# Biases and a mask put into PSUM by identity products, and the last FFN's ends cut into 128-column pieces

## Chip, cores and metric

One Trainium2 chip; the kernel runs on all 8 cores. Each core takes 8 of 64 images through the whole network with its own copy of the weights, and no core waits for another. The metric is the device time of the slowest core in microseconds: 179.21 us before the change (median of three runs, 178.94 to 179.46).

## What is computed

A small vision tower in fp32. Per image: a patch tokenizer with local and global attention gives 5 tokens of 256 channels; then four layers, each an attention-like part and an FFN part, each `h = layernorm(h + part(h))`. The parts that the change touches, besides one line of the tokenizer:

```
# second attention (16 heads of 64), 5 tokens per image, causal with a soft penalty
scores = 1/8 * q @ k^T  + (-50) * causal
attn = softmax(scores) ; out = (attn @ v) @ Wr

# coupling, three cycles; gelu is the exact one
out = x
repeat 3 times:
    h  = gelu(out @ w1 + b1)        # 256 -> 256
    h  = gelu(h @ w2 + b2)          # 256 -> 128
    h  = gelu(h @ w3 + b3)          # 128 -> 64
    tf = sigmoid(h @ w4 + b4)       # 64 -> 1
    coupling = 0.1 + range * (0.7*gf + 0.3*tf - 0.5) * 2
    out = out + coupling * twist(out)
# gf: a second small net (gc) on the mean over an image's tokens, once

# last FFN: hidden width 1024, weights ternary with a scale per column
h = silu((x@w1)*s1) * ((x@w2)*s2)
h = gelu((h@h1)*sh1) ; h = gelu((h@h2)*sh2)
out = (h@w3)*s3
```

## The kernel before

Per core there are N = 40 tokens (8 images of 5) and 128 partitions. In most parts channels lie on partitions, 256 channels as two tiles of 40 columns. In the last FFN the tokens lie on partitions instead, in two groups of 64 (40 used): each group computes one half of the 1024 hidden columns, so the result of one layer is 128 x 512, kept as two chunks of 256 columns. Between two layers TensorE transposes a chunk in two tiles of 128 columns, VectorE copies it out of PSUM, and it becomes the stationary operand of the next layer.

Every engine has its own instruction queue, written out by hand in the order of the stages, and waits on counting semaphores (`S.given(name, times)`: the times-th signal of that name). `SHARED` at the top lists which signals share a semaphore and in which order they come. Nothing is planned automatically; the order of the text is the order of the queue. An fp32 product is two passes of TensorE, so one product shows as two matmul records.

`keep_warm(n, bank)` (line 389) issues n bf16 products of 128 x 512 zeros into a bank that nobody needs. They stand at places where TensorE would wait.

*Tokenizer* (TensorE, line 530). Between the class query's product (`gq`) and the wait for the normalised tokens `lon` stand two fillers.

*Second attention.* TensorE turns `q2r` and `k2r` (lines 779 and 784), issues one filler into bank 2 (786) and computes the scores of 8 head pairs into banks 2 and 3 (794). VectorE adds the mask `attmask` while it copies the scores to SBUF (1379, one operation per bank), takes the maximum per row (1382) and subtracts it (1384); ScalarE takes the exponential (1748).

*Coupling.* `first layer`: the products of cn1 are made once, before the cycles, since later inputs are linear in two fixed products `p0` and `q0`. ScalarE applies Gelu with the bias `cn_b1` in two halves (1771, the bias is one value per partition and differs between the two tiles), TensorE takes each half as it comes (`second`, 852), ScalarE Gelu with `cn_b2` out of bank 5 (1777), TensorE `third` (859), ScalarE Gelu with `cn_b3` out of bank 6 (1782), TensorE `fourth` (862), ScalarE Tanh with half of `cn_b4` out of bank 7 (1791; the sigmoid is made of it). VectorE then mixes `coup`, `p0` and `q0` to the next cycle's input `pre0` or `pre1`. Fillers stand between the layers (868 to 885). The product helper `wide` (428) writes three copies of the 40 columns side by side.

*Last FFN.* TensorE's order is w1 chunk 0, the statistics of the norm (`squares`, 436), w1 chunk 1, w2 chunk 0, w2 chunk 1, transposes of chunk 0, then `hidden` twice and w3. The norm is not applied to the input: its root `root_tok` is a scale of ScalarE's Silu (1822) and of VectorE's gate (1567). The Silu table is loaded (`table`, 1602) after the root. At the other end the last chunk of the second hidden layer goes through scaling (1559), Gelu (1828), two transposes (934), one copy (1554) and the second half of the w3 products (978).

## Time and profile before

| what | value |
|---|---|
| median of three runs | 179.21 us |
| profiled execution, its own time | 179.71 us |
| its span on the slowest core (core 1) | 177.9 us |
| spans of the eight cores | 175.4 to 177.9 us |
| PE, PEld busy | 168.3 us (95%), 111.9 us (63%) |
| DVE, ACT, POOL busy | 77.3 us (43%), 62.2 us (35%), 4.6 us (3%) |
| chain that ended last | PE 79%, DVE 8%, ACT 5%, DMA 4%, issue 3% |
| largest group | L392, 141 fillers, 38.7 us |

PE, PEld, DVE, ACT, POOL and SP are TensorE's matmuls, its weight loads, VectorE, ScalarE, GpSimd and SyncE. Times in the trace count from the start of the span of core 1 unless another core is named. PE's 95% include the fillers and the modelled tail of each matmul, so it does not say how much useful work there is; what a stage is worth is read from its own stretch of the timeline. Transfers are over by about 116 us, before the coupling and the last FFN begin.

### The profile page before, as it was taken

How to read it: one execution, taken by the hardware profiler on the slowest of the kernel's cores; microseconds unless marked ns; L12 is line 12 of the kernel's file. 1: busy time of each engine (PE TensorE's matmuls, PEld its weight loads, DVE VectorE, ACT ScalarE, POOL GpSimd, SP SyncE). 2: the span in 40 equal slices, each digit the busy share in tenths (PEclk: the TensorE clock that was granted, in tenths of full speed). 3: DMA queues.
4: the chain of work that ended last, by engine and by line, in shares of the span. 5: the costliest groups of instructions: out<-in, count | busy, mean ns of one | idle time of the engine just before them, and what ended most of it. 6: DMA issues, size and time to landing. Idle time of an engine off the chain costs nothing.

```text
span 177.9 us, 3027 instructions; the slowest of 8 cores (175.4 to 177.9 us)
## 1 busy us (share of the span) xinstructions
PE 168.3 (95%) x1221; PEld 111.9 (63%) x1221; DVE 77.3 (43%) x256; ACT 62.2 (35%) x154; POOL 4.6 (3%) x19
## 2 busy tenths in 40 slices
PE   7999999999999999999999998999999999799971
PEld 2667797978667744466666562685549867465640
DVE  0056763235897275430563347043454922422122
ACT  2046214287331062352082333154343724500031
POOL 6000000000000000000000200000000000000000
PEclk9999999699999999999999999999999999999999
DMA  5999999999999989999999998100000000000000
GB/s 149 239 314 331 347 355 315 369 333 344 344 381 346 351 285 335 342 332 354 330 356 352 342 319 314 71 0 4 0 0 0 4 0 0 0 6 0 0 0 9
DMA packets 3715, 36.79 MB, mean 207 GB/s; under 512 B 558, under 2 KB 726, under 8 KB 1782
## 3 DMA queue, kind: packets, MB, share of 16 engines
q1 hardware_dynamic: 3702, 36.61, 61.1%
q8 instruction: 9, 0.15, 0.3%
q14 instruction: 4, 0.03, 0.1%
HBM read 36.57 MB, written 0.04 MB: 206 GB/s over the span
## 4 chain that ended last, share of the span: by engine, by line
PE 79%; DVE 8%; ACT 5%; DMA 4%; issue 3%; SPq 1%; DVEq 0%; ACTq 0%
PE bank L392 14%; PE bank L410 9%; PE bank L948 8%; PE bank L655 6%; PE bank L432 5%; DMA WL<-in_first 4%; PE bank L671 3%; PE bank L594 3%; PE bank L600 2%; PE bank L506 2%; PE bank L456 2%; PE bank L934 1%; PE bank L471 1%; PE bank L978 1%; PE bank L514 1%
## 5 line engine op out<-in xcount | busy, mean ns | idle before, releaser
L392 PE MATMUL bank<-filler 128*128 128x512 bf16 x141 | 38.7, 392 | 1.3 <-POOL filler L1840 1.3
L392 PEld LDWEIGHTS bank<-filler 128*128 128x128 bf16 x141 | 13.1, 107 | 12.3 <-issue 3.3
L1602 ACT ACT_TABLE_LOAD x12 | 15.4, 1283 | 0.9 <-PEq L2023 0.7
L948 PE MATMUL bank<-BIG,SCR 128*64 128x256 f32 x128 | 14.9, 383 | 0.6 <-DVE SCR L1554 0.6
L948 PEld LDWEIGHTS bank<-BIG,SCR 128*64 128x64 f32 x128 | 9.0, 137 | 5.2 <-issue 1.5
L655 PE MATMUL bank<-BIG,Z 128*64 128x384 f32 x64 | 10.9, 489 | 0.0
L410 PE MATMUL bank<-WF,TOK 128*128 128x128 f32 x48 | 7.5, 308 | 0.3 <-DVE WF L1048 0.2
L410 PEld LDWEIGHTS bank<-WF,TOK 128*128 128x128 f32 x48 | 6.7, 215 | 1.6 <-DVE WF L1048 0.7
L655 PEld LDWEIGHTS bank<-BIG,Z 128*64 128x64 f32 x64 | 4.4, 137 | 5.1 <-issue 4.8
L1828 ACT ACTIVATE SCR<-SCR 128x256 f32<-128x256 f32 x4 | 1.7, 417 | 15.4 <-DVE SCR L1559 15.4
L471 PE MATMUL bank<-WL 128*128 128x288 f32 (+1 forms) x20 | 6.4, 477 | 0.3 <-DMA WL<-in_first 0.3
L1613 ACT ACTIVATE SQ<-Z 128x80 f32<-128x80 f32 x6 | 1.6, 270 | 14.1 <-DVE Z L1221 6.8
L471 PEld LDWEIGHTS bank<-WL 128*128 128x128 f32 (+1 forms) x20 | 4.4, 231 | 2.5 <-DMA WL<-in_first 1.3
L1606 ACT ACTIVATE ST<-bank,SM 128x41 f32<-128x41 f32 (+1 forms) x8 | 2.3, 293 | 10.5 <-PE bank L432 9.8
L671 PE MATMUL bank<-BIG,SCR 128*64 128x256 f32 x48 | 5.8, 385 | 0.0
L1554 DVE COPY SCR<-bank 128x256 f32<-128x256 f32 x6 | 2.5, 425 | 7.5 <-PE bank L934 7.5
L410 PE MATMUL bank<-Z,MAM 128*128 128x128 f32 x48 | 5.8, 277 | 0.0
L600 PEld LDWEIGHTS bank<-WF,SCR 128*128 128x128 f32 x40 | 5.1, 191 | 1.1 <-issue 0.7
L410 PEld LDWEIGHTS bank<-Z,MAM 128*128 128x128 f32 x48 | 5.5, 192 | 0.1
L1004 DVE TENSOR_TENSOR Z<-bank,H 128x80 f32<-128x80 f32 x4 | 1.0, 242 | 10.5 <-PE bank L448 7.1
L600 PE MATMUL bank<-WF,SCR 128*128 128x8 f32 x40 | 5.0, 251 | 0.0
L432 PE MATMUL bank<-SQ,SM 128*128 128x120 f32 x28 | 4.9, 299 | 0.0
(369 smaller groups left out, 281.8 us busy)
## 6 DMA issues: line engine op xcount, KB each, us to landing
BIG<-in_w_exp SPq DMA_DIRECT2D x4, 2304.0 KB, 35.8
BIG<-in_w_fh SPq DMA_DIRECT2D x3, 2304.0 KB, 24.8
WL<-in_w_l SPq DMA_DIRECT2D x1, 4096.0 KB, 57.1
MAM<-in_w_l SPq DMA_DIRECT2D x1, 2192.0 KB, 25.8
MAM<-in_w_mam SPq DMA_DIRECT2D x1, 2176.0 KB, 19.5
TOK<-in_w_f SPq DMA_DIRECT2D x1, 2048.0 KB, 36.6
WF<-in_w_f SPq DMA_DIRECT2D x1, 1729.0 KB, 20.1
TOK<-in_w_tok SPq DMA_DIRECT2D x1, 1536.0 KB, 14.6
```

The costliest lines, as they stand in the source:

```text
L392: pe.matmul(BANK[bank], filler[:, 0:P], filler[:, :], start=True, stop=True)
L410: ins = pe.matmul(out, w[:, k, (at + i) * P:(at + i + 1) * P], over(x[:, k], times), start=(k == 0 and not onto), stop=(k == CT - 1), skip ...
L432: ins = pe.matmul(out[rows], w(k), over(x(k), times), start=(k == 0), stop=(k == kt - 1))
L456: ins = pe.matmul(out[g * G:(g + 1) * G, 0:n], x[k], w[:, k, at[g]:at[g] + n], start=(start and k == 0), stop=(stop and k == kt - 1))
L471: ins = pe.matmul(BANK[m][:, 0:NP], conv_in[0:r, k, m * P:(m + 1) * P], conv_in[0:r, k, C:], start=(k == 0), stop=(k == KCT - 1))
L506: ins = pe.matmul(BANK[4 + m][:, 0:NP], w["la_wkv"][:, k, m * P:(m + 1) * P], pen[:, k], start=(k == 0), stop=(k == CT - 1))
L594: ins = pe.matmul(BANK[bank + half][:, side * HALF_DI:(side + 1) * HALF_DI], at_step[r, t], x[r], start=True, stop=True)
L600: ins = pe.matmul(tokens(BANK[1][:, m * N:(m + 1) * N])[:, :, t], hs[t][:, m * P:(m + 1) * P], tokens(c_own)[:, :, t], start=True, stop=True)
L655: ins = pe.matmul(BANK[bank][g * G:(g + 1) * G, 0:HID], x[k], w[2 * j + g][name][:, k], start=(k == 0), stop=(k == CT - 1))
L671: ins = pe.matmul(BANK[7][g * G:(g + 1) * G, 0:C], gT[j % 2][:, i, g * G:(g + 1) * G], w[2 * j + g]["W2"][:, i], start=(j == 0 and i == 0) ...
L948: ins = pe.matmul(BANK[bank + chunk][og * G:(og + 1) * G, 0:C], a[:, j, g], wh[name][:, 4 * g + j, at:at + C], start=(n == 0), stop=(n == 7))
L1602: act.preload_act_table_set(name)
```

## The change

Five things are done together.

1. Tokenizer: four fillers instead of two.
2. Second attention: one filler is replaced by two identity products that write `attmask` into banks 2 and 3; the score products add onto it. VectorE takes maximum and difference straight from the banks.
3. Coupling: identity products write `cn_b2`, `cn_b3`, `cn_b4` into banks 5, 6, 7, and the layers' products add onto them, so Gelu and Tanh have no bias operand. `cn_b1` is added by VectorE to `p0` once (`biased0`), so the first Gelu is one operation over 80 columns. Seven fillers go.
4. Last FFN, start: w1 and w2 by chunks in turn, the statistics after the first half of the first chunk, chunk 0 in pieces of 128 columns through Silu, gate, transpose and copy.
5. Last FFN, end: the last chunk in pieces of 128 columns from the scaling to the w3 products.

The diff, cut to its core (the lists of signals and the renumbered constants are left out):

```diff
-                keep_warm(2, 0)
+                keep_warm(4, 0)
                 pe.wait_ge(*S.given("lon"))
...
-                keep_warm(1, 2)
+                for odd in range(2):
+                    pe.matmul(tiles(BANK[2 + odd], N, 4), ident, over(sm("attmask"), 4), start=True, stop=False, skip_group_check=True)
                 pe.wait_ge(*S.given("q2c"))
...
-                                            k2[r, i, g * G:g * G + N], start=True, stop=True)
+                                            k2[r, i, g * G:g * G + N], start=False, stop=True, skip_group_check=True)
...
+                def bias(bank, name, rows=P):
+
+                    pe.matmul(BANK[bank][0:rows, 0:N], ident[:, 0:rows], sm(name).to_broadcast([P, N]), start=True, stop=False,
+                              skip_group_check=True)
+
                 def second(c):
-                    out, times = several(BANK[5], 0, N, N)
-                    for k in range(CT):
-                        pe.wait_ge(*S.given("c1_act", CT * c + k + 1))
-                        ins = pe.matmul(out, w["cn2"][:, k], over(cn_a[:, k], times), start=(k == 0), stop=(k == CT - 1))
-                    ins.then_inc(S["c2"], 1)
+                    pe.wait_ge(*S.given("c1_act", c + 1))
+                    wide(BANK[5], lambda k: w["cn2"][:, k], lambda k: cn_a[:, k], CT, "c2", onto=True)
...
+                bias(5, "cn_b2")
                 second(0)
                 pe.wait_ge(*S.given("gc_act"))
                 pe.matmul(BANK[4][0:64, 16:16 + B], w["gc2"][:, 0], gc_a, start=True, stop=True).then_inc(S["gc"], 1)
-                keep_warm(2, 6)
+                keep_warm(1, 6)
+                bias(6, "cn_b3", 64)
                 pe.wait_ge(*S.given("c2_act"))
                 third()
...
-                keep_warm(1, 7)
+                bias(7, "cn_b4")
                 pe.wait_ge(*S.given("c3_act"))
                 fourth()
                 for c in range(1, CYCLES):
-                    keep_warm(7, 5)
+                    keep_warm(6, 5)
+                    bias(5, "cn_b2")
                     second(c)
-                    keep_warm(2, 6)
+                    keep_warm(1, 6)
+                    bias(6, "cn_b3", 64)
                     pe.wait_ge(*S.given("c2_act", c + 1))
                     third()
-                    keep_warm(2, 7)
+                    keep_warm(1, 7)
+                    bias(7, "cn_b4")
                     pe.wait_ge(*S.given("c3_act", c + 1))
                     fourth()
...
+                def turn_piece(i, src, chunk, ready, j):
+
+                    pe.wait_ge(*S.given(f"{ready}_{chunk}", j + 1))
+                    at = (2 * chunk + j) * P
+                    pe.transpose(BANK[PIECES[i][j]][:, 0:P], src[:, at:at + P], ident).then_inc(S[f"f_turned_{i}_{chunk}_{j}"], 1)
+
+                def outer(name, bank, chunk, k):
+                    for g in range(2):
+                        at = g * HALF3 + chunk * C
+                        ins = pe.matmul(BANK[bank + chunk][g * G:(g + 1) * G, 0:C], x[k], wf[name][:, k, at:at + C],
+                                        start=(k == 0), stop=(k == CT - 1))
+                    return ins
+
+                outer("w1", 2, 0, 0)
+                squares(6, 7)
+                outer("w1", 2, 0, 1).then_inc(S["w1_0"], 1)
+                outer("w2", 0, 0, 0)
+                outer("w2", 0, 0, 1).then_inc(S["w2_0"], 1)
+                outer("w1", 2, 1, 0)
+                outer("w1", 2, 1, 1).then_inc(S["w1_1"], 1)
+                outer("w2", 0, 1, 0)
+                turn_piece(0, f1g, 0, "f1g", 0)
+                outer("w2", 0, 1, 1).then_inc(S["w2_1"], 1)
+                turn_piece(0, f1g, 0, "f1g", 1)
...
+                    if i == 0:
+                        pe.wait_ge(*S.given("fT_0_0"))
+                        part(0, 0, 2)
+                        pe.wait_ge(*S.given("fT_0_0", 2))
+                        part(0, 2, 2)
...
                     if j == 1:
-                        turn(2, fx[1], 1, "fx_1")
+                        turn_piece(2, fx[1], 1, "fx_1", 0)
+                        turn_piece(2, fx[1], 1, "fx_1", 1)
...
-                for odd in range(2):
-                    tt(own[:, 4 * odd:4 * odd + 4], sc[:, odd].rearrange("p (i n) -> p i n", n=N), over(sm("attmask"), 4), ALU.add)\
-                        .then_inc(*did())
-                dve.wait_ge(*did.latest())
-                reduce(s2m, own, ALU.max).then_inc(*did())
-                dve.wait_ge(*did.latest())
-                tt(own, own, last(s2m, N), ALU.subtract).then_inc(*did("s2_shift"))
+                sc = sc.rearrange("p o (i n) -> p o i n", n=N)
+                reduce(s2m.rearrange("p (o i) -> p o i", o=2), sc, ALU.max).then_inc(*did())
+                dve.wait_ge(*did.latest())
+                tt(own.rearrange(by_bank, o=2), sc, last(s2m, N).rearrange(by_bank, o=2), ALU.subtract).then_inc(*did("s2_shift"))
...
-                tt(p0, tiles(BANK[2], N), over(rstd, CT), ALU.mult).then_inc(*did("c1_scaled"))
+                tt(p0, tiles(BANK[2], N), over(rstd, CT), ALU.mult).then_inc(*did())
+                dve.wait_ge(*did.latest())
+                tt(biased0, p0, last(sm("cn_b1"), N), ALU.add).then_inc(*did("c1_scaled"))
...
+                inner(0, "f1x")
+                outer(0)
+                gated(slice(0, P), 1, "f1g_0")
+                gated(slice(P, C), 2, "f1g_0")
+                inner(1, "f1x_1")
+                turned_piece(0, 0, 0)
+                turned_piece(0, 0, 1)
+                outer(1)
+                gated(slice(C, 2 * C), 3, "f1g_1")
                 turned(0, 1)
                 norm(6, h[1])
...
+                for j in range(2):
+                    cols = slice(C + j * P, C + (j + 1) * P)
+                    tt(fx[1][:, cols], BANK[1][:, j * P:(j + 1) * P], s["h2_s"][:, cols], ALU.mult).then_inc(*did("h2_scaled_1"))
+                for j in range(2):
+                    turned_piece(2, 1, j)
...
-                    for m in range(CT):
-                        act_fn(cn_a[:, m], x[:, m], ACT.Gelu, bias=sm("cn_b1", m))\
-                            .then_inc(*did("c1_act"))
+                    act_fn(cn_a, x, ACT.Gelu).then_inc(*did("c1_act"))
...
-                    act_fn(cn_b, BANK[5][:, 0:N], ACT.Gelu, bias=sm("cn_b2")).then_inc(*did("c2_act"))
+                    act_fn(cn_b, BANK[5][:, 0:N], ACT.Gelu).then_inc(*did("c2_act"))
...
-                    act_fn(cn_c, BANK[6][0:64, 0:N], ACT.Gelu, bias=sm("cn_b3", rows=64)).then_inc(*did("c3_act"))
+                    act_fn(cn_c, BANK[6][0:64, 0:N], ACT.Gelu).then_inc(*did("c3_act"))
...
-                    act_fn(cn_t, BANK[7][:, 0:N], ACT.Tanh, scale=0.5, bias=consts[:, 1:2]).then_inc(*did("c4_act"))
+                    act_fn(cn_t, BANK[7][:, 0:N], ACT.Tanh, scale=0.5).then_inc(*did("c4_act"))
...
+                for cols in (slice(0, P), slice(P, C), slice(C, 2 * C)):
+                    if cols.start == C:
+                        act.wait_ge(*S.given("f1x_1"))
                     act_fn(f1s[:, cols], f1x[:, cols], ACT.Silu, scale=root_tok).then_inc(*did("f1_silu"))
```

On VectorE `inner` scales a chunk of w1, `outer` a chunk of w2, `gated` multiplies the two, and `turned_piece` copies one transposed tile out of its bank. ScalarE's last Gelu is issued as two pieces of 128 columns.

## Rows read from the trace of the kernel before

**Rows 1.** Spans and mean granted clock of the cores.
```profile
core 1: 177.9 us, clock 0.989
core 2: 176.5 us, clock 0.996
```

**Rows 2.** Stretch of core 1: us, busy PE, PEld, DVE, ACT, POOL, granted clock, DMA.
```profile
29.50:34.00 4.50, 4.31 (x22) 3.95 (x21) 1.26 (x6) 1.16 (x6) 0.00 (x0) 0.62 1.00 348
```

**Rows 3.** The same stretch of core 7.
```profile
29.50:34.00 4.50, 4.30 (x36) 3.84 (x34) 1.85 (x10) 1.98 (x10) 0.00 (x0) 1.00 0.99 336
```

**Rows 4.** Timeline of core 1, tokenizer: start, us, engine, line, operation [idle before].
```profile
29.27 0.59 PE L392 MATMUL bank<-filler 128*128 128x512 bf16 x2
...
30.05 1.70 PE L410 MATMUL bank<-WF,TOK 128*128 128x128 f32 x8 [0.19 <-DVE WF L1048]
```

**Rows 5.** Timeline of core 1, second attention.
```profile
105.35 0.38 PE L392 MATMUL bank<-filler 128*128 128x512 bf16 x1
105.91 0.68 PE L794 MATMUL bank<-SCR 64*64 64x40 f32 x32 [0.17 <-DVE SCR L1373]
...
106.65 0.56 DVE L1379 TENSOR_TENSOR SCR<-bank,SM 128x160 f32<-128x160 f32 x2 [0.56 <-PE bank L794]
...
107.24 0.49 DVE L996 TENSOR_REDUCE SCR<-SCR 128x8 f32<-128x320 f32 x1
...
108.39 1.04 PE L392 MATMUL bank<-filler 128*128 128x512 bf16 x4
...
109.93 0.67 PE L808 MATMUL bank<-SM,SCR 128*128 128x128 f32 x4 [0.51 <-DVE SCR L1392]
```

**Rows 6.** VectorE by line and shape, all stages: busy us, mean ns.
```profile
L996 DVE TENSOR_REDUCE SCR<-bank 128x80 f32<-128x400 f32 x1 | 0.6, 574 | 1.1 <-PE bank L720 1.1
L996 DVE TENSOR_REDUCE SCR<-SCR 128x80 f32<-128x400 f32 x1 | 0.6, 569 | 0.0
```

**Rows 7.** ScalarE by line and shape in the last FFN: busy us, mean ns.
```profile
L1828 ACT ACTIVATE SCR<-SCR 128x256 f32<-128x256 f32 x4 | 1.7, 417 | 15.4 <-DVE SCR L1559 15.4
L1822 ACT ACTIVATE SCR<-SCR,ST 128x256 f32<-128x256 f32 x2 | 0.9, 501 | 0.0
```

**Rows 8.** Timeline of core 1, coupling.
```profile
118.46 1.28 ACT L1602 ACT_TABLE_LOAD   x1
...
120.99 0.61 PE L392 MATMUL bank<-filler 128*128 128x512 bf16 x2
...
121.53 0.42 PE L432 MATMUL bank<-SCR,WF 128*64 128x120 f32 x2
...
124.30 0.55 ACT L1771 ACTIVATE SCR<-SCR,SM 128x40 f32<-128x40 f32 x2 [0.98 <-DVE SCR L1443]
...
125.42 0.29 ACT L1777 ACTIVATE SCR<-bank,SM 128x40 f32<-128x40 f32 x1 [0.58 <-PE bank L856]
...
125.77 0.42 PE L432 MATMUL bank<-SCR,WF 128*64 128x120 f32 x2
...
126.12 0.60 PE L392 MATMUL bank<-filler 128*128 128x512 bf16 x2
...
126.65 0.48 PE L432 MATMUL bank<-SCR,WF 64*128 64x120 f32 x2
```

**Rows 9.** Timeline of core 1, last FFN.
```profile
150.13 1.28 ACT L1602 ACT_TABLE_LOAD   x1
...
152.05 0.48 DVE L1567 SCALAR_TENSOR_TENSOR SCR<-SCR,ST 128x256 f32<-128x256 f32 x1 [0.19 <-ACT SCR L1822]
...
152.59 0.44 PE L934 MATMUL bank<-SM,SCR 128*128 128x128 f32 x2 [0.34 <-DVE SCR L1567]
...
153.64 1.95 PE L948 MATMUL bank<-BIG,SCR 128*64 128x256 f32 x16 [0.61 <-DVE SCR L1554]
...
170.97 0.44 PE L934 MATMUL bank<-SM,SCR 128*128 128x128 f32 x2
...
171.93 1.08 PE L978 MATMUL bank<-WF,SCR 128*64 128x256 f32 x8 [0.52 <-DVE SCR L1554]
```

More of the change, by code:

```diff
@@ L357, in tower @@
         coup = [c_(N) for _ in range(CYCLES - 1)]
-        pre0, pre1, jpre, scaled, prod_j, mix_s, mix_b, p0, q0 = (c_(CT, N) for _ in range(9))
+        pre0, pre1, jpre, scaled, prod_j, mix_s, mix_b, p0, q0, biased0 = (c_(CT, N) for _ in range(10))
         both_c, slope_x, slope_j, base_x, base_j, gft = (c_(N) for _ in range(6))
@@ L426, in average, with wide @@
                 ins.then_inc(S[signal], 1)
-            def wide(bank, w, x, kt, signal=None, at=0, apart=N, rows=slice(0, P)):
+            def wide(bank, w, x, kt, signal=None, at=0, apart=N, rows=slice(0, P), onto=False):
                 out, times = several(bank, at, N, apart)
                 for k in range(kt):
-                    ins = pe.matmul(out[rows], w(k), over(x(k), times), start=(k == 0), stop=(k == kt - 1))
+                    ins = pe.matmul(out[rows], w(k), over(x(k), times), start=(k == 0 and not onto), stop=(k == kt - 1),
+                                    skip_group_check=onto)
                 if signal:
@@ L922, in last_ffn, with turn_tile @@
                 pe.wait_ge(*S.given("z", 7))
-                for name, bank in (("w1", 2), ("w2", 0)):
-                    for chunk in range(2):
-                        at = chunk * C
-                        two_groups(BANK[bank + chunk], x, wf[name], CT, C, at=(at, HALF3 + at)).then_inc(S[name], 1)
-                        if bank == 2 and chunk == 0:
-                            squares(6, 7)
+                def turn_tile(i, src, chunk, j):
+                    return pe.transpose(BANK[TURNS[i] + chunk][:, j * P:(j + 1) * P],
+                                        src[:, (2 * chunk + j) * P:(2 * chunk + j + 1) * P], ident)
@@ L931, in turn @@
                 def turn(i, src, chunk, ready):
                     pe.wait_ge(*S.given(f"{ready}_{chunk}"))
-                    for j in range(2):
-                        ins = pe.transpose(BANK[TURNS[i] + chunk][:, j * P:(j + 1) * P],
-                                           src[:, (2 * chunk + j) * P:(2 * chunk + j + 1) * P], ident)
-                    ins.then_inc(S[f"f_turned_{i}_{chunk}"], 1)
+                    turn_tile(i, src, chunk, 0)
+                    turn_tile(i, src, chunk, 1).then_inc(S[f"f_turned_{i}_{chunk}"], 1)
@@ L954, in hidden @@
                         pe.wait_ge(*S.given(f"hidden_w_in_{load}", 16))
[L955 to L956 removed]
+                    if i == 0:
[3 more added lines that the diff above has]
+                        part(0, 2, 2)
+                    else:
+                        pe.wait_ge(*S.given(f"fT_{i}_0"))
+                        part(0, 0, 4)
                     turn(i, src, 1, ready)
@@ L1362, in attention2 @@
             def attention2():
-                for i, (a, x) in enumerate((("gc_b3", 0.5), ("cn_b4", 0.5), ("sign", -1.0), ("range", 0.3), ("range", 0.7))):
+                for i, (a, x) in enumerate((("gc_b3", 0.5), ("sign", -1.0), ("range", 0.3), ("range", 0.7))):
                     ts(consts[:, i:i + 1], sm(a), x, None, ALU.mult).then_inc(*did("consts"))
@@ L1418, in coupling @@
                 dve.wait_ge(*S.given("gc_act", 3))
-                ts(gf, gf, consts[:, 4:5], 0.1, ALU.mult, ALU.add).then_inc(*did())
+                ts(gf, gf, consts[:, 3:4], 0.1, ALU.mult, ALU.add).then_inc(*did())
                 dve.wait_ge(*did.latest())
@@ L1425, in couple @@
                 def couple(c):
-                    stt(coup[c], cn_t, consts[:, 3:4], gft, ALU.mult, ALU.add).then_inc(*did("coupled"))
+                    stt(coup[c], cn_t, consts[:, 2:3], gft, ALU.mult, ALU.add).then_inc(*did("coupled"))
                     dve.wait_ge(*did.latest())
                 def prepared(base, slope):
-                    ts(scaled, slope, consts[:, 3:4], None, ALU.mult).then_inc(*did())
+                    ts(scaled, slope, consts[:, 2:3], None, ALU.mult).then_inc(*did())
                     tt(slope, slope, over(gft, CT), ALU.mult).then_inc(*did())
@@ L1442, in coupling @@
                 dve.wait_ge(*did.latest())
-                tt(pre0, pre0, p0, ALU.add).then_inc(*did("pre"))
+                tt(pre0, pre0, biased0, ALU.add).then_inc(*did("pre"))
                 tt(jpre, over(coup[0], CT), p0, ALU.mult).then_inc(*did())
@@ L1554, in turned, with turned_piece @@
                     copy(fT[i][:, j], src).then_inc(*did(f"fT_{i}_{chunk}"))
+                def turned_piece(i, chunk, j):
+                    dve.wait_ge(*S.given(f"f_turned_{i}_{chunk}_{j}"))
+                    src = BANK[PIECES[i][j]][:, 0:P].rearrange("p (g n) -> p g n", n=G)
+                    copy(fT[i][:, 2 * chunk + j], src).then_inc(*did(f"fT_{i}_{chunk}"))
                 def scaled(i, name, bank, chunk):
@@ L1825, in last_ffn @@
                     for c in range(2):
-                        act.wait_ge(*S.given(f"{name}_scaled_{c}"))
-                        cols = slice(c * C, (c + 1) * C)
-                        act_fn(fx[i][:, cols], fx[i][:, cols], ACT.Gelu).then_inc(*did(f"fx_{i}_{c}"))
+                        for j in range(2 if (i, c) == (1, 1) else 1):
+                            act.wait_ge(*S.given(f"{name}_scaled_{c}", j + 1))
+                            cols = slice(C + j * P, C + (j + 1) * P) if (i, c) == (1, 1) else slice(c * C, (c + 1) * C)
+                            act_fn(fx[i][:, cols], fx[i][:, cols], ACT.Gelu).then_inc(*did(f"fx_{i}_{c}"))
                 table("natural_log_exp_and_others")
```

63 lines of the change are left out of this document (30 added, 33 removed).

## The prediction

> **What bounds the kernel now.** I read the spans of the cores first. The time is that of the slowest core, and the cores fall into two sorts: the longest is core 1 with 177.9 us, the longest of those without a slow stretch is core 2 with 176.5 [rows 1]. Stretches of the trace show why: from 29.5 to 34.0 us core 1 had a mean granted clock of 0.62, core 7 had 1.00 in the same stretch, and core 1 got 22 matmuls through where core 7 got 36 [rows 2, 3]. Cores 0 and 3 show the same 0.62 as core 1, cores 2 and 4 to 6 the 1.00 of core 7. The two levels are 1.2 and 2.4 GHz; what TensorE did before the clock fell were narrow fp32 products, two fillers and an idle gap of 0.19 us [rows 4]. The low clock thus costs about 177.9 - 176.5 = 1.4 us on the cores that set the time.
>
> After that I read the timeline of the four places that the diff touches. None of them is bound by throughput; each is a chain of one engine handing to the next: TensorE to VectorE to ScalarE in the second attention [rows 5], ScalarE to TensorE in the coupling [rows 8], ScalarE's table load and then VectorE at the start of the last FFN, TensorE in its middle, all three at its end [rows 9]. What a step on such a chain loses in duration moves the end by as much, until another engine's queue is late.
>
> The sum is made against the profiled execution: span 177.9, time 179.71, so 1.81 lie around the span. That run is 0.5 above the median of the three runs shown (179.21); I subtract these 0.5 at the end.
>
> **Tokenizer: four fillers for two.** A pair of fillers shows 0.59 us [rows 4], of which the second adds about 0.2; two more add 0.43, end at about 30.13 and hold back the gk products, which started at 30.05: +0.1 on every core (0 to +0.2). In exchange the idle gap of 0.19 us is filled and the stretch that ends with the fall holds twice the filler columns. Cores that were past the gap at another moment kept their full clock with the same instructions, so the fall is marginal and I take it as cured: -1.4 on the slowest cores, net -1.3. Bounds: -1.4 and, if the clock falls just the same, +0.2.
>
> The Trainium skill (TensorE: Matmul & The Clock Gate, section "Why this matters for your kernels") ties a fall of the clock in mid-kernel to long idle gaps between bursts of matmuls. By that rule 0.19 us of idle can't be the cause, and filling it changes nothing; that is rival B below. The row speaks against it: the fall came after a gap that short.
>
> **Second attention: mask in PSUM.** Two VectorE additions of the mask, 0.56 us together, started at 106.65, and the maximum followed at 107.24 [rows 5]; without them it starts at 106.65: 0.59 gone. The maximum and the subtraction now read PSUM. A reduce of 400 columns took 574 ns from a bank and 569 from SBUF [rows 6], so that costs nothing. Against this TensorE, instead of one filler, runs two fp32 identity products of 160 columns ahead of the scores. They lie between the end of the transposes and the scores at 105.91, where the filler started at 105.35 [rows 5]. Each is two passes; from the matmuls of 256 columns in the last FFN (16 in 1.95 us, 0.12 each, two column groups side by side) [rows 9] I estimate 0.13 to 0.15 a pass, 0.55 in all: ready at 105.9, and a late start of the scores by 0.07 (0 to 0.2). What is late next are the four fillers behind the v2 products, which start at 108.39 and end near 109.3 at 0.22 each; the transposes that waited until 109.93 would now be due at about 109.4 [rows 5]. So the gain is 0.5 (0.3 to 0.59). The dropped constant on VectorE lies at the stage's start, where VectorE waits, and costs or gives nothing.
>
> **Coupling: biases in PSUM.** An activation with a pointer operand of 256 columns takes 501 ns, one without 417 [rows 7], both from SBUF: 0.084 for the pointer. Per cycle the Gelu of the second and third layer and the Tanh lose it. The first layer's two Gelus of 40 columns took 0.55 together [rows 8]; as one of 80 without a pointer I estimate 0.25 (417 less 176 columns at 0.97 ns, which is the slope from 0.29 at 40 columns to 0.50 at 256, both with a pointer [rows 7, 8]). But the first half's products used to run beside the second Gelu, so of the 0.30 only about 0.03 is gained.
>
> TensorE gets nine bias products for seven fillers (25 fillers before, 18 after). A product of two passes over 120 columns holds the queue 0.35 (third layer at 125.77, next filler at 126.12) [rows 8]; one over 40 columns I put at 0.24, two passes at the 0.12 of the last FFN's; bounds 0.1 and 0.35. A filler costs 0.22. In cycles 1 and 2 the third layer waits for ScalarE, which ends at 125.42 + 0.29 = 125.71 (start 125.77), so the 0.084 counts in full. Ahead of the fourth stand two fillers from 126.12 that let it start only at 126.65 [rows 8], 0.08 after the Gelu would allow; with one filler and one bias it comes 0.07 to 0.16 sooner, say 0.11. Cycle: 0.03 + 0.084 + 0.11 + 0.084 = 0.31; two cycles 0.62. In cycle 0 the queue itself is the bound: the two fillers from 120.99 let the third layer start at 121.53 [rows 8] and not sooner; one filler and one bias in their place take about as long, and ahead of the fourth a bias is added to the filler that stays. I count 0 there and 0.08 for the Tanh. Sum 0.7 (-0.6 to +1.0: at the low end the nine biases take more of the queue than the seven fillers gave, 9 x 0.24 - 7 x 0.22 = 0.6, all of it on the path, and nothing is saved; at the high end cycle 0 gains the 0.3 of the others). The one operation that VectorE gains ahead of the first Gelu costs nothing: its input is ready when the table load starts at 118.46, that load lasts 1.28, and two operations of 80 columns at about 0.25 end near 119.0. Behind it VectorE's sum for the global net comes 0.25 later; if TensorE's queue stood there the second layer would start 0.1 late, which is inside the bounds.
>
> **Last FFN, start.** The statistics of the norm go behind four matmuls instead of eight: 4 x 0.11 = 0.44 sooner, and with them the root and the Silu table, loaded from 150.13 for 1.28 [rows 9], since the table is what the first Silu waits for. The four matmuls moved behind the statistics end near 149.5; their scaling is done near 150.2, before the Silu at 151.0: hidden. Then pieces of 128 columns instead of 256 on the chain: Silu (128 columns at 0.97 ns) -0.12, gate -0.13, one transpose less -0.1, copy -0.13; VectorE's price per column is about 1 ns, from reduces of 320 columns (0.49) and 400 (0.57) [rows 5, 6]. Sum 0.44 + 0.48 = 0.92 on the hidden products, which started at 153.64 [rows 9]: 152.7. The second pieces: the first half of the first hidden product lasts 0.9 and the second piece's copy is due 0.55 after the first, so it hides. The scaling of the other half of w1 stands ahead of the copies on VectorE, which the transpose hides; the gate of the second chunk is due near 154.0, its transposes near 154.5: hidden by 0.4. I take 0.9 (0.5 to 1.0: the low end keeps only the 0.44 and the transpose).
>
> **Last FFN, end.** The transposes at 170.97 wait for TensorE's queue, not for the Gelu, so halved scaling and Gelu give nothing. Copy and product now go by pieces: the first piece's transpose and copy are 0.1 + 0.13 shorter, so the product that started at 171.93 [rows 9] starts 0.25 sooner, and the second piece is copied beside it. 0.25 (0.1 to 0.35).
>
> **Sum.** 177.9 - 1.3 - 0.5 - 0.7 - 0.9 - 0.25 = 174.25; plus 1.81 is 176.05; less 0.5 is 175.55. I say 175.5.
>
> **Rivals.** B: the clock falls on some core all the same, because its place depends on when a core passes, and eight cores pass. For it: three of eight cores fell, others didn't, so chance has a part. Against: the change doubles the fillers just there. The time is then 175.5 + 1.4 = 176.9. The forecast's mirror, that the runs without a profile had no fall to cure, gives the same number.
>
> C: the bias and mask products stand on the path. For it: cycle 0, where TensorE's queue is late already, and 0.24 against 0.22 in place of a filler. Against: the slack in cycles 1 and 2. The coupling then gives nothing and the attention 0.3: 175.5 + 0.7 + 0.2 = 176.4.
>
> D, slower than before: the coupling has 18 fillers for 25, and the clock falls there and stays at 1.2 GHz through the three cycles. In the tokenizer a stretch of 4.5 us at 0.62 cost 1.4, so 0.82 per us of clock lost [rows 1, 2]; 14 us of coupling at 0.5 would cost 5.7: 181.2. It decides from about 10 us at the low clock on (4.2 us of price); one short fall is not enough. Against it: the cycles get shorter as the fillers go, and the stretch from 118 to 132 stood at full clock.
>
> E: the change does less than it says because the pieces' fixed costs eat what the columns save: the FFN gives 0.55 in place of 1.15, 176.1.
>
> **How the numbers follow.** Forecast 0.64 (own range 174.7 to 176.3, E's time in it), B 0.14, C 0.12, D 0.03; B with C (177.8) 0.05, a remainder at no change 0.02. A change under 0.3% (0.54 us) can't be told from none. Faster than 178.67: forecast, B, C and both together, 0.95; same 0.02; slower 0.03. The range from 174.6 to 177.2 holds forecast, B and C.
>
> **What would show it.** Right: every core at 1.00 from 29.5 to 34; the maximum within 0.1 of the end of the scores; activations of the coupling near 0.2 us with the layers' starts bound by ScalarE; the Silu table 0.4 sooner against the norm's input, the first hidden product 0.9 sooner; last product 0.25 sooner. Wrong: a clock under 1 anywhere between 30 and 170 us; the coupling's products starting right behind fillers with ScalarE long done; VectorE between the first transpose and its copy.

## The result, and the profile after

The changed kernel took 177.41 us in the median of five runs, the kernel before 179.35 beside it: ratio 0.9885 with an interval of 0.9836 to 0.9934. It is faster, but less than forecast: 177.41 lies above the 175.5 and outside the range. In many executions here and in the experiments some cores ran 5 to 30 us longer at a lower mean clock (mostly 0.80 to 0.89), whatever the kernel; these cores are left out everywhere, an execution without one is called undisturbed (e1 and e3 had none, so the medians expected of them can't be compared), and the experiments are compared core by core. The four undisturbed executions of the changed kernel say more than their median: 176.09, 177.33, 177.41 and 177.61.

The profiled execution is the one of 176.09 us. Spans and mean granted clock of two of its cores, one of the shortest and one of the longest:

```profile
core 0: 173.9 us, clock 0.995
core 2: 174.2 us, clock 0.995
```

No core has a long span and a low clock, as core 1 had in [rows 1]; all eight lie between 173.9 and 174.2. Its timelines are read stage by stage, from one norm's output `z` to the next (start, duration, engine, line, operation). First the kernel before, core 1, with one line of the last FFN that is needed below:

```profile
60.79 0.24 DVE L1221 TENSOR_TENSOR Z<-bank,H 128x80 f32<-128x80 f32 x1 [1.77 <-PE bank L635]
...
99.45 0.24 DVE L1360 TENSOR_TENSOR Z<-SCR 128x80 f32<-128x80 f32 x1
...
115.82 0.24 DVE L1004 TENSOR_TENSOR Z<-bank,H 128x80 f32<-128x80 f32 x1 [3.52 <-PE bank L448]
...
131.78 0.24 DVE L1476 TENSOR_TENSOR Z<-SCR 128x80 f32<-128x80 f32 x1
...
147.23 0.24 DVE L1004 TENSOR_TENSOR Z<-bank,H 128x80 f32<-128x80 f32 x1 [2.07 <-PE bank L397]
...
153.07 0.42 DVE L1554 COPY SCR<-bank 128x256 f32<-128x256 f32 x1 [0.53 <-PE bank L934]
```

The same outputs in the changed kernel, core 2, behind the tokenizer's four fillers:

```profile
29.12 1.02 PE L393 MATMUL bank<-filler 128*128 128x512 bf16 x4
...
59.13 0.24 DVE L1258 TENSOR_TENSOR Z<-bank,H 128x80 f32<-128x80 f32 x1 [1.77 <-PE bank L637]
...
97.80 0.24 DVE L1397 TENSOR_TENSOR Z<-SCR 128x80 f32<-128x80 f32 x1
...
113.67 0.24 DVE L1041 TENSOR_TENSOR Z<-bank,H 128x80 f32<-128x80 f32 x1 [3.52 <-PE bank L450]
...
129.01 0.24 DVE L1512 TENSOR_TENSOR Z<-SCR 128x80 f32<-128x80 f32 x1
...
144.46 0.24 DVE L1041 TENSOR_TENSOR Z<-bank,H 128x80 f32<-128x80 f32 x1 [2.07 <-PE bank L398]
```

The differences are the stages: second attention 16.37 before, 15.87 after (0.50 less); coupling 15.96 and 15.34 (0.62 less); third attention, which wasn't changed, 15.45 both times.

Second attention of the changed kernel, core 2, against [rows 5]:

```profile
103.71 0.71 PE L789 MATMUL bank<-SM 128*128 128x160 f32 x4
104.35 0.68 PE L797 MATMUL bank<-SCR 64*64 64x40 f32 x32
105.09 0.49 DVE L1033 TENSOR_REDUCE SCR<-bank 128x8 f32<-128x320 f32 x1 [0.65 <-PE bank L797]
```

The maximum starts 0.06 after the scores end (105.03), and out of the bank it takes the 0.49 that it took out of SBUF.

Coupling, cycle 0 and the start of cycle 1, core 2, against [rows 8]:

```profile
118.81 0.20 ACT L1832 ACTIVATE SCR<-bank 128x40 f32<-128x40 f32 x1 [0.49 <-PE bank L433]
118.92 0.39 PE L393 MATMUL bank<-filler 128*128 128x512 bf16 x1
119.24 0.31 PE L857 MATMUL bank<-SM 128*64 128x40 f32 x2
119.38 0.40 PE L433 MATMUL bank<-SCR,WF 128*64 128x120 f32 x2
120.36 0.48 PE L433 MATMUL bank<-SCR,WF 64*128 64x120 f32 x2
...
122.06 0.27 ACT L1827 ACTIVATE SCR<-SCR 128x80 f32<-128x80 f32 x1 [0.98 <-DVE SCR L1479]
```

An activation without its bias operand takes 0.20 instead of 0.29, the joined Gelu 0.27 instead of 0.55. In cycle 0 ScalarE is done at 119.01 and the third layer starts at 119.38, behind a filler and a bias product: there TensorE's queue is the bound. In cycles 1 and 2 the third layer starts right behind its Gelu (123.38 after 123.32), but the fourth still starts 0.16 after the Gelu's end (124.20 after 124.04), behind its bias product.

Last FFN, start, core 2, against [rows 9]:

```profile
146.94 1.28 ACT L1659 ACT_TABLE_LOAD   x1
148.75 0.61 DVE L1615 SCALAR_TENSOR_TENSOR SCR<-SCR,ST 128x128 f32<-128x128 f32 x2 [0.52 <-ACT SCR L1878]
149.16 0.33 PE L947 MATMUL bank<-SM,SCR 128*128 128x128 f32 x1
149.28 0.42 DVE L1605 TENSOR_TENSOR SCR<-bank,BIG 128x256 f32<-128x256 f32 x1
149.41 0.65 PE L952 MATMUL bank<-TOK,Z 128*64 128x256 f32 x4
149.61 0.28 DVE L1595 COPY SCR<-bank 128x128 f32<-128x128 f32 x1
150.00 0.33 PE L947 MATMUL bank<-SM,SCR 128*128 128x128 f32 x1
150.26 1.95 PE L978 MATMUL bank<-BIG,SCR 128*64 128x256 f32 x16
...
152.14 0.44 PE L935 MATMUL bank<-SM,SCR 128*128 128x128 f32 x2
```

From `z` (144.46) to the first hidden product (L978) it is 5.80; before it was 153.64 - 147.23 = 6.41: 0.61 less, not 0.92. The end of the FFN, core 2:

```profile
167.59 0.44 PE L947 MATMUL bank<-SM,SCR 128*128 128x128 f32 x2
167.96 0.49 DVE L1595 COPY SCR<-bank 128x128 f32<-128x128 f32 x2 [1.05 <-PE bank L947]
168.31 1.08 PE L1014 MATMUL bank<-WF,SCR 128*64 128x256 f32 x8 [0.28 <-DVE SCR L1595]
```

From the transposes to the product 0.72, where [rows 9] have 0.96.

So every changed stage gave something, and the profiled execution stands where the sum put it (176.09; the sum said 176.05 before its last step). That agreement is partly luck. The last FFN's start gave 0.29 less than its term and the coupling 0.08 less. This was made up ahead of the first `z` (60.79 and 59.13), where the profiles differ by 1.66 and the sum has 1.3: 0.15 of it is there before the first changed instruction (the tokenizer's fillers start at 29.27 [rows 4] and 29.12), and the other 1.51 is what the missing fall is worth in these two profiles. What the sum doesn't explain is why most executions take 1.3 us more than that one.

### The profile page after: what moved, and what is told of

The parts are those of the page before. It is cut to its first block, busy times and chain, and to the rows that moved or that the text cites. A ratio compares the mean times of both kernels' runs of the same rounds, so it can differ in the third digit from the quotient of the medians.

```text
span 174.2 us, 3057 instructions; the slowest of 8 cores (173.9 to 174.2 us)
## 1 busy us (share of the span) xinstructions
PE 167.1 (96%) x1236; PEld 112.0 (64%) x1236; DVE 77.1 (44%) x258; ACT 61.4 (35%) x153; POOL 4.6 (3%) x19
## 4 chain that ended last, share of the span: by engine, by line
PE 86%; DVE 4%; DMA 4%; ACT 2%; issue 2%; SPq 1%; DVEq 0%
PE bank L393 16%; PE bank L411 9%; PE bank L978 8%; PE bank L433 6%; PE bank L657 6%; DMA WL<-in_first 4%; PE bank L673 3%; PE bank L596 3%; PE bank L602 2%; PE bank L508 2%; PE bank L398 2%; PE bank L473 1%; PE bank L426 1%; PE bank L1014 1%; PE bank L458 1%
## 5 line engine op out<-in xcount | busy, mean ns | idle before, releaser
L393 PE MATMUL bank<-filler 128*128 128x512 bf16 x134 | 36.9, 393 | 1.3 <-POOL filler L1897 1.3
L978 PE MATMUL bank<-BIG,SCR 128*64 128x256 f32 x128 | 14.9, 383 | 0.0
L978 PEld LDWEIGHTS bank<-BIG,SCR 128*64 128x64 f32 x128 | 8.7, 137 | 4.7 <-issue 0.7
L1885 ACT ACTIVATE SCR<-SCR 128x256 f32<-128x256 f32 (+1 forms) x5 | 1.8, 372 | 13.9 <-DVE SCR L1600 11.4
L411 PE MATMUL bank<-WF,TOK 128*128 128x128 f32 x48 | 6.5, 281 | 0.1
L411 PEld LDWEIGHTS bank<-WF,TOK 128*128 128x128 f32 x48 | 5.8, 191 | 1.1 <-DVE WF L1159 0.6
L596 PE MATMUL bank<-padded_d,steps 64*128 64x256 f32 x36 | 4.8, 399 | 0.0
```

The costliest lines, as they stand in the source:

```text
L393: pe.matmul(BANK[bank], filler[:, 0:P], filler[:, :], start=True, stop=True)
L411: ins = pe.matmul(out, w[:, k, (at + i) * P:(at + i + 1) * P], over(x[:, k], times), start=(k == 0 and not onto), stop=(k == CT - 1), skip ...
L596: ins = pe.matmul(BANK[bank + half][:, side * HALF_DI:(side + 1) * HALF_DI], at_step[r, t], x[r], start=True, stop=True)
L978: ins = pe.matmul(BANK[bank + chunk][og * G:(og + 1) * G, 0:C], a[:, j, g], wh[name][:, 4 * g + j, at:at + C], start=(n == 0), stop=(n == 7))
```

## The experiments

All twelve in one table. Each execution gives eight cores; a core counts as full at a mean clock of 0.993 to 1.000, as fallen from there down to 0.965. A fall is one short stretch at 1.2 GHz, as in [rows 2]; where it lies only a profile shows. Kernels of one series ran on the same chip with the kernel before beside them, the series A to D on four different chips; differences are taken within a series.

| series | kernel | full cores: number, median us | fallen cores: number, median us |
|---|---|---|---|
| first | changed | 30, 174.0 | 8, 175.45 |
| A | before | 45, 176.1 | 12, 177.45 |
| A | changed, again (e1) | 28, 174.1 | 8, 175.5 |
| A | nine bias products of 120 columns (e2) | 40, 174.35 | 0 |
| A | two tokenizer fillers (e3) | 17, 174.2 | 3 with one fall, 175.3; 4 with two, 177.0 |
| A | kernel before with four tokenizer fillers (e4) | 40, 176.0 | 0 |
| B | before | 33, 176.4 | 11, 177.7 |
| B | 120 columns in the first cycle (e5) | 30, 174.5 | 0 |
| B | w2's last half later (e6) | 26, 174.8 | 4, 176.05 |
| B | VectorE's scaling later (e7) | 34, 174.4 | 2, 175.65 |
| B | old coupling (e8) | 36, 175.0 | 0 |
| C | before | 44, 176.1 | 14, 177.4 |
| C | changed, third time (e9) | 38, 174.0 | 6, 175.5 |
| C | 120 columns in the first cycle (e10) | 48, 174.2 | 0 |
| C | seeds early (e11) | 46, 173.6 | 0 |
| D | before | 10, 176.0 | 0 |
| D | without half of w2 (e12) | 14, 173.8 | 4, 175.45 |

### Does the clock still fall, and where? (e1 to e4)

Theory M: the fall in the tokenizer is cured, and a new one has come up in the coupling's first cycle, where products of 40 columns stand in the place of fillers. Theory S: the fall has stayed in the tokenizer.

e1, the changed kernel as it is:

> The changed kernel itself, to see its clock in more executions. In the five measured so far the cores are either at about 174 us of span or, one to four of eight in an execution, at 175.1 to 175.7 with a mean clock of 0.989; the profiled one had none of these and took 176.09 us. Theory M (the fall has moved): the clock now falls in cycle 0 of the coupling, where bias products of 40 columns stand for fillers of 512; a profile that catches such a core shows a granted clock under 1 somewhere from 119 to 125 us, and 1.00 from 29 to 34. Theory S (it stayed): the fall is still the one of the tokenizer, and the profile shows it between 29 and 34 us. Both: median 177.0 to 177.6.

Its profile caught a fall. The core's span and clock, three stretches of it (length, busy PE, PEld, DVE, ACT, POOL, granted clock, DMA) and its fillers, then the same fillers on core 7 of the same execution:

```profile
core 6: 175.1 us, clock 0.989
```

```profile
28.00:34.00 6.00, 5.81 (x44) 4.83 (x46) 2.62 (x13) 2.62 (x12) 0.00 (x0) 1.00 0.98 341
113.00:120.00 7.00, 6.75 (x57) 5.75 (x55) 2.24 (x11) 3.55 (x10) 0.00 (x0) 1.00 0.02 6
120.00:124.00 4.00, 4.00 (x15) 2.23 (x14) 2.21 (x11) 0.47 (x2) 0.00 (x0) 0.57 0.00 0
```

```profile
120.18 2.73 PE L393 MATMUL bank<-filler 128*128 128x512 bf16 x6
```

```profile
120.72 1.47 PE L393 MATMUL bank<-filler 128*128 128x512 bf16 x6
```

The tokenizer has its 1.00, the stretch from 120 us on has 0.57: six fillers take 2.73 where they take 1.47 on core 7. Ahead of it TensorE was busy 6.75 of 7.00 us, mostly with narrow fp32 products. In the profiles of e1, e6, e7, e9 and e12, which all have the 40-column biases, eight cores show a fall, and all eight have it between 119 and 125 us.

e2, all nine bias products over 120 columns, whose results beyond the first 40 nobody reads:

```diff
-                    pe.matmul(BANK[bank][0:rows, 0:N], ident[:, 0:rows], sm(name).to_broadcast([P, N]), ...
+                    pe.matmul(BANK[bank][0:rows, 0:3 * N], ident[:, 0:rows], sm(name).to_broadcast([P, 3 * N]), ...
```

> The changed kernel with the nine bias products over 120 columns (the three copies that the layers' products write) instead of 40. Same instructions in the same order. Theory M: the stretch of cycle 0 gets its columns back, no core falls outside the end, all spans near 174.1 and the median at 176.0 to 176.4. Theory S: nothing changes in the tokenizer, one or more cores per execution stay at 175.1 to 175.7, median 177.0 to 177.6. If a bias pass of 120 columns were longer than its weight load, the span of an undisturbed core would rise by up to 0.5.

None of 40 cores fell, for 0.25 on each; the one undisturbed execution took 176.50, just above the expected range. The order and the instructions are the same; only the columns per bias product differ. The wider products also delay what follows (the fourth layer of cycle 0 starts 6.85 after `z` instead of 6.69), so by itself this run does not tell columns from delay. The later runs speak against delay: e8 has no fall with the third and fourth layer 5.71 and 6.70 after `z`, as in the changed kernel (5.71 and 6.69), and e11 has none with them 0.4 earlier.

e3 takes the two new tokenizer fillers away again (`keep_warm(4, 0)` back to `keep_warm(2, 0)`):

> The changed kernel with two fillers in the tokenizer, as before. Theory M: now both places fall, more cores per execution than in the changed kernel are about 1.4 longer, and a core that falls in both is about 2.8 longer: median 177.3 to 178.6; the profile shows a clock of about 0.6 from 29 to 34 us on some cores. Theory S: two fillers or four make no difference: the number of long cores and the median (177.0 to 177.6) stay.

Seven of 24 cores fell; by span and clock four of them twice. Core 3 of its profile, stretches as above:

```profile
28.00:33.50 5.50, 5.31 (x31) 4.82 (x31) 1.30 (x7) 1.69 (x8) 0.00 (x0) 0.69 1.01 335
...
121.00:126.00 5.00, 5.00 (x21) 2.97 (x19) 2.32 (x11) 0.94 (x5) 0.00 (x0) 0.66 0.00 0
```

Both falls in one core, each at its own place: they are two separate things.

e4, the kernel before with `keep_warm(4, 0)` in the tokenizer and nothing else:

> The kernel before with four fillers in the tokenizer and nothing else changed. Theory M: the coupling of before keeps its 25 fillers, so no core falls anywhere: all spans 176.1 to 176.6, median 178.1 to 178.5, a ratio of 0.993 to 0.996. Theory S: the clock falls as before on some core in every execution and the fillers cost their 0.1: 179.2 to 179.6.

No fall in 40 cores, against 12 of 57 before. Within the series a fallen core of the kernel before is 1.4 us longer (177.45) than a core of e4 (176.0), which doesn't show the two fillers' cost at all. Its one undisturbed execution took 178.11 us, against 179.35 for the kernel before in the comparison at the top, another series. S is refuted, and M's two halves are shown one by one.

### Is it the first cycle alone, and the bias products alone? (e5, e8, e10)

e5 and e10 (the same kernel twice) give the 120 columns only to the first cycle's three products (`bias(5, "cn_b2", n=3 * N)` and so on).

> The changed kernel with the three bias products of the coupling's first cycle over 120 columns instead of 40 (their results in the other 80 columns are read by nobody); the six of the later cycles as they were. Theory M (the fall sits in the first cycle because its 40-column products are all that stands there): no undisturbed core with one fall out of some 30, where the changed kernel has about 1 in 5; cores at full clock 174.1 to 174.2 us, 0.1 to 0.25 less than with all nine widened (174.35). Rival theory A (it takes the wider products of all three cycles, since the fall is granted at 120.2 us but carried by what follows): still 1 core in 5 or 10 at 175.4 us with a clock of 0.989.

> The changed kernel with the three bias products of the coupling's first cycle over 120 columns, once more. Theory M: no core with a fall; 0.15 us more than the changed kernel's cores at full clock (the three wider seeds delay the first cycle by as much), and 0.7 to 1.0 us less than the changed kernel's median where no core is disturbed.

78 cores, none fallen: theory A falls. The coupling takes 15.49 instead of 15.34 us, 0.15 as expected; the full cores of e5 are at 174.5, above the expected 174.2, as all of series B are some 0.3 longer (the kernel before 176.4 for 176.1). Undisturbed executions took 176.71 to 177.03 in series B, 176.31 and 176.67 in series C; those of the changed kernel in series C (e9) 176.14, 177.19 and 177.35. The first of these has no fallen core, the other two have; e9 was expected to fall in 1 core in 5 and fell in 6 of 44.

e8 puts the coupling of the kernel before (bias operands, two halves of the first Gelu, 25 fillers) into the changed kernel:

> The changed kernel with the coupling as before the change (bias operands in ScalarE, two halves of the first Gelu, 25 fillers); tokenizer, second attention and last FFN as changed. Theory M: the coupling takes 15.9 to 16.0 us again instead of 15.34, the cores at full clock have 174.7 us (0.6 more), and no core has a fall, or 1 in 40; the slowest of eight undisturbed cores is then 0.0 to 0.7 us better than that of the changed kernel in the executions where that one has a fall. Rival theory S (falls come from elsewhere, as the tokenizer): 1 core in 5 at 176.1 us.

No fall in 36 cores, full cores at 175.0, 0.6 above e7's 174.4. The coupling's `z` lines on core 0:

```profile
113.65 0.24 DVE L1034 TENSOR_TENSOR Z<-bank,H 128x80 f32<-128x80 f32 x1 [3.52 <-PE bank L450]
...
129.62 0.24 DVE L1503 TENSOR_TENSOR Z<-SCR 128x80 f32<-128x80 f32 x1
```

15.97 us again. So the coupling part gains 0.6 on each core and brings the fall. What that is worth for the metric depends on how often a fall comes. The three undisturbed executions of e8 took 177.01 to 177.18. Beside them e7, which has the changed coupling, took 176.32 and 176.67 without a fallen core and 177.70 with one, and e5 with its wider products 176.71 to 177.03. The changed kernel itself, which did not run in series B, had a fallen core in five of seven: there this part gave back about what it had gained, or more.

### Where the last FFN's 0.3 us went (e6, e7, e12)

Three kernels; e6 and e7 are compared with the changed kernel's profile and with each other, as the changed kernel did not run in series B. W and H are told in the last one's expectation. Theory Q blames TensorE's queue, in which four w2 products and the second lone transpose stand ahead of the hidden products; theory V blames VectorE's scaling between the first transpose and its copy.

e6 moves the four w2 products behind the first four hidden ones:

```diff
-                outer("w2", 0, 1, 1).then_inc(S["w2_1"], 1)
                 turn_piece(0, f1g, 0, "f1g", 1)
...
                         part(0, 0, 2)
+                        outer("w2", 0, 1, 1).then_inc(S["w2_1"], 1)
```

> The changed kernel with the last four w2 products (second half of chunk 1) moved behind the first four hidden products. Theory Q (the missing 0.3 us at the last FFN's start is TensorE's queue: these four and the second lone transpose stand ahead of the hidden products): from the input of the last FFN to the first hidden product 5.45 to 5.6 us instead of 5.80, and 0.05 to 0.3 us off the span, less what the later w2 chunk costs VectorE's second gate. Rival theory V (VectorE's scaling of w1 chunk 1 between the first transpose and its copy is what makes it late): 5.75 to 5.85, no gain.

Core 2, last FFN (`z` at 144.38):

```profile
149.96 1.08 PE L977 MATMUL bank<-BIG,SCR 128*64 128x256 f32 x8 [0.29 <-DVE SCR L1595]
150.84 0.63 PE L952 MATMUL bank<-TOK,Z 128*64 128x256 f32 x4
151.51 0.42 DVE L1610 TENSOR_TENSOR SCR<-bank,BIG 128x256 f32<-128x256 f32 x1 [1.50 <-PE bank L952]
...
152.51 0.44 PE L935 MATMUL bank<-SM,SCR 128*128 128x128 f32 x2 [0.17 <-DVE SCR L1615]
```

The first hidden product comes after 5.58, as Q said. But VectorE's scaling of that w2 chunk (L1610), which the second gate needs, now waits 1.50 us for its products, the transposes of chunk 1 start 8.13 after `z` instead of 7.68, and the full cores are 0.4 longer than e7's. The earlier product bought nothing.

e7 moves VectorE's scaling (`inner(1, "f1x_1")`) behind the first copy:

> The changed kernel with VectorE's scaling of w1 chunk 1 moved behind the copy of the first transposed piece (its copy has a signal of its own). Theory V: the copy starts 0.35 to 0.38 us after its transpose instead of 0.45, and the first hidden product comes 0.1 us earlier or more (5.6 to 5.7 us after the input). Theory Q: the copy comes 0.08 us earlier, and the first hidden product stays at 5.75 to 5.80 us, since TensorE's queue is not there yet. Both: the third Silu is 0.3 to 0.6 us later, which may cost the second chunk's gate up to 0.2 us.

Core 2 (`z` at 144.57):

```profile
149.26 0.33 PE L947 MATMUL bank<-SM,SCR 128*128 128x128 f32 x1
...
149.62 0.29 DVE L1595 COPY SCR<-bank 128x128 f32<-128x128 f32 x1 [0.16 <-PE bank L947]
...
150.36 1.95 PE L978 MATMUL bank<-BIG,SCR 128*64 128x256 f32 x16
```

The copy starts 0.36 after its transpose instead of 0.45, the hidden product 5.79 after `z`, as before the edit. V falls.

e12 leaves the four products out, so its output is not the wanted one:

> The changed kernel without the four last w2 products (the second half of chunk 1's sum, so that chunk's gate is computed from a part of its input); all else as changed. Theory W (from the input of the last FFN to the transposes of chunk 1 TensorE's work is the bound: 7.68 us in the changed kernel, 8.13 with these four moved later): the transposes of chunk 1 come 0.5 to 0.65 us earlier after the input (7.05 to 7.2 us), the first hidden product 0.2 to 0.3 us earlier (5.5 to 5.6 us), cores at full clock 0.4 to 0.6 us shorter. Rival theory H (the hand-overs between gate, transpose and copy are the bound, the four products lie in their gaps): the transposes of chunk 1 at 7.5 to 7.7 us, the cores 0.0 to 0.2 us shorter.

Core 2 (`z` at 144.45):

```profile
149.60 0.48 DVE L1594 COPY SCR<-bank 128x128 f32<-128x128 f32 x2
...
150.03 1.95 PE L977 MATMUL bank<-BIG,SCR 128*64 128x256 f32 x16 [0.30 <-DVE SCR L1594]
...
151.91 0.44 PE L935 MATMUL bank<-SM,SCR 128*128 128x128 f32 x2
```

The first hidden product comes after 5.58, the transposes of chunk 1 after 7.46, full cores at 173.8 (the changed kernel has 174.0 to 174.1 in other series). For the transposes that is 0.22 where W wanted 0.5 to 0.65: of the four products' 0.65 us two thirds lie in TensorE's gaps, as H said of all, and 0.22 are on the path. Without them TensorE waits 0.30 us for the copy, so the hand-over is the bound right behind. Neither theory had it whole.

### The first cycle's seeds moved ahead (e11)

The seeds of banks 5 and 7, 120 columns wide, take the place of two fillers at the end of the second attention; the first cycle's filler ahead of the third layer gives way to a wide seed of bank 6.

```diff
                 centred_sum(BANK[6][:, 0:CT * N], acc2, row_sum[:, 0:1]).then_inc(S["r2"], 1)
-                keep_warm(2, 0)
+                bias(5, "cn_b2", n=3 * N)
+                bias(7, "cn_b4", n=3 * N)
...
-                bias(5, "cn_b2")
                 second(0)
...
-                keep_warm(1, 6)
-                bias(6, "cn_b3", 64)
+                bias(6, "cn_b3", 64, n=3 * N)
                 pe.wait_ge(*S.given("c2_act"))
                 third()
...
-                bias(7, "cn_b4")
+                keep_warm(1, 2)
```

> The changed kernel with the first cycle's seeds out of the way: those of banks 5 and 7, over 120 columns, issued at the end of the second attention in place of its two last fillers; that of bank 6, over 120 columns, in place of the one filler ahead of the third layer; one filler ahead of the fourth. Path: second, third and fourth layer start 0.1, 0.3 and 0.5 us earlier than in the changed kernel, of which 0.3 us reach the end, since VectorE's gate value (its copy ends 0.3 us before it is needed) is late next: cores at full clock 0.2 to 0.35 us under the changed kernel's. Clock, by theory M: open; the stretch from 114 to 120 us keeps as many columns as with e5's edit but for the 240 that moved ahead of 114, so no fall, or fewer than 1 core in 10. If M is wrong and only fillers hold the clock there: 1 core in 5 or more.

Core 5, coupling:

```profile
112.87 0.24 DVE L1040 TENSOR_TENSOR Z<-bank,H 128x80 f32<-128x80 f32 x1 [3.52 <-PE bank L450]
...
118.15 0.41 PE L433 MATMUL bank<-SCR,WF 128*64 128x120 f32 x2
...
119.12 0.48 PE L433 MATMUL bank<-SCR,WF 64*128 64x120 f32 x2
...
127.76 0.24 DVE L1511 TENSOR_TENSOR Z<-SCR 128x80 f32<-128x80 f32 x1
```

The third layer starts 5.28 after `z` instead of 5.71, the fourth 6.25 instead of 6.69, and the stage takes 14.89 instead of 15.34, 0.45 where the expectation let 0.3 through. 46 full cores at 173.6, 0.4 under the changed kernel's of the same series, none fallen, with two fillers fewer in all than the changed kernel: so it isn't the number of fillers alone that holds the clock there. Its only undisturbed execution took 176.26 us. The gain per core and the missing falls are shown; the median of its whole time over several undisturbed executions isn't.

## Why the prediction missed

**Four of the five terms held.** Second attention 0.50 for 0.5; coupling 0.62 for 0.7, of which cycle 0 gave 0.09 for 0.08 (from `z` to cycle 1's first Gelu 8.39, before 124.30 - 115.82 = 8.48 [rows 8]); the FFN's end 0.24 for 0.25; the tokenizer's cure 1.24 by whole times of e4 (against the kernel before in another series) and 1.51 by the two profiles, for 1.3.

**First failed step: a fall was priced for the tokenizer alone.** The forecast took the clock as settled once the tokenizer was cured. The coupling's clock stood in rival D only, as a fall through all three cycles with a price of 5.7 us and the remark that one short fall is not enough. One short fall is what came: in 22 of 118 cores of the changed kernel, longer by 1.4 us in the median (B's price, at another place). It is the prediction's own sign of being wrong, a clock under 1 between 30 and 170 us. The time is that of the slowest of eight cores. If the cores fell independently, an execution would be without a fall in 0.81 to the 8th power, 0.19; of seven undisturbed ones two were (176.09 and 176.14), and the other five took 177.19 to 177.61. 176.05 + 1.4 = 177.45, beside the measured 177.41. The trace before could have warned: the prediction's own reading of [rows 2 to 4] was narrow fp32 products ahead of a fall on some cores, and the change puts just such products where fillers had been. That reading was applied to the place of the old fall and not to the fillers removed from the coupling.

The prediction also miscounted these. The coupling goes from 25 fillers to 17, eight and not seven fewer (seven is the difference of the whole kernel, 141 to 134, with two more in the tokenizer and one less in the attention). The one it missed is in cycle 0: it lets a filler stay ahead of the fourth layer, where the diff has `bias(7, "cn_b4")` in the place of `keep_warm(1, 7)`. So cycle 0 keeps one filler of three, and that is the cycle in which the clock fell. The fillers missing there are not the whole of it: e5 has no more of them, and with its wider products no core fell.

The rule that the prediction weighed against [rows 4], the Trainium skill's (TensorE: Matmul & The Clock Gate, section "Why this matters for your kernels"), ties a fall to long idle gaps. The trace doesn't agree with that as the cause here either: before the fall of e1 TensorE was busy 6.75 of 7.00 us, and e2 cured it with the same instructions in the same order.

**Second failed step: "less 0.5".** The profiled execution of before stood 0.5 over the median, and the prediction took that from the sum. But that run's span was the span of a fallen core, 177.9, and the sum had removed the fall already: it went on from core 2's 176.5 [rows 1], which is also the longest of the 45 full cores before in series A. Without the subtraction the sum says 176.05 for an execution without a fall; there are two, at 176.09 and 176.14.

**Third: the FFN's start was sized 0.9 and gave 0.61.** In steps, before and after: `z` to the table load 2.90 and 2.48 (0.42 for 0.44); table to gate 1.92 and 1.81 (0.11 for 0.12); gate to transpose 0.54 and 0.41 (0.13 for 0.13); transpose to copy 0.48 and 0.45 (0.03 for 0.10); copy to hidden product 0.57 and 0.65 (0.08 lost where 0.13 was to be gained). The last term is the one that failed: the copy became shorter, but the prediction's parts counted VectorE's price and not what the text puts into TensorE's queue between the first transpose and the hidden products. In e12, with four products less there, copy to hidden product is 0.43, the predicted 0.44. The sign named for this, VectorE between transpose and copy, was seen and was harmless (e7).

Of the rivals, E's FFN of 0.55 is under the 0.85 measured (0.61 + 0.24); C was wrong about the stages, though cycle 0 is bound by the queue as it said.

## What to carry to other kernels

Here fillers held a clock as well as a wait (e4, e8): when narrow products replace them, look at every place where fillers go, and price one short fall there against the slowest of all cores, not the typical one. If a seed product is narrow anyway, widening it cost little here (0.15 us for three of 120 columns) and kept the clock. And a profile-to-median correction must not be subtracted when the change removes what made that profile long.

## What the runs showed of the chip

- The clock fell to 1.2 GHz after stretches in which TensorE was busy nearly throughout (6.75 of 7.00 us) with fp32 products of 1 to 120 columns and a few fillers; the same instructions kept the full clock on four cores of five. Which cores fall changes from execution to execution.
- A bias product of 120 columns is only 0.07 to 0.11 us dearer than one of 40: two passes show 0.48 against 0.41 in the profiles of e5 and of the changed kernel (128 rows), 0.42 against 0.31 (64 rows).
- An activation of 40 columns out of PSUM takes 0.20 without and 0.29 with a pointer operand, near the 0.084 that [rows 7] showed for 256 columns out of SBUF. Those two rows are of different functions (Silu with, Gelu without), so that the price is the same at either width is not shown.
